# LN2's tile split in its natural layout and transposed by DMA, context and x issued from ScalarE's queue, and all five orders of work redrawn

## The chip, the core and the metric

One NeuronCore of a Trainium2 chip runs the whole program: TensorE (PE), VectorE (DVE), ScalarE (ACT), GpSimd (POOL) and SyncE (SP), which only issues DMAs here. The metric is the time of one execution on the device, in microseconds (us); smaller is better. The median of three runs of the kernel before is 334.3 us.

## The reference, cut to what matters

```python
x = x + cross_attention(layernorm(x), ctx, Wq, Wk, Wv, Wo, gq, gk)   # x: 8 x 128 x 256, ctx: 8 x 128 x 128
x = x + ffn(layernorm(x), gate, up, down)                            # 4-bit weights, MLP 2048
# attention: 16 heads of 128; q and k are RMS-normalised per head (1/sqrt of a mean of squares), then
#   softmax(q k^T / sqrt(128)) v, heads joined, times Wo
# ffn: gelu(x Wg^T) * (x Wu^T), times Wd^T; a weight is one of 16 values (a 4-bit code) times a block scale
```

The second layer norm, called LN2 below, takes 128 rows of the sum after attention, one batch at a time, and hands them to the feed-forward part.

## The kernel before, in words

**Precision.** Every product of 32-bit numbers is made of three fp16 products: each operand is split into a high part and the rest, `hi = fp16(a)` on ACT and `lo = fp16(a - hi)` on DVE, and PE adds hi*hi, hi*lo and lo*hi (function `three`).

**Stages.** Attention runs in 32 steps t, four for each of the 8 batches (four heads at a time). A step projects keys (`project_keys`) and queries, normalises them, makes the scores, the softmax, the weighted sum over the context (`mix`) and adds its heads to the output (`project_out`). Steps overlap: in one turn s of the loop, PE projects keys for t = s+3, queries for s+2, scores s+1, transposes softmax weights of s-1 and mixes s-3. The feed-forward part follows: 32 tiles u, each 12 products 512 wide (`gates_and_ups`) and, two tiles later, 12 products 256 wide (`downs`). Tiles 0 to 3 need LN2 of batches 0 to 3; tiles from u = 4 on need all eight batches.

**What sets the order.** Nothing is scheduled by a compiler. Each engine runs a list: the prologue (steps up to about t = 10) is written out call by call, then the loop `for s in range(LEAD, LAST)` repeats a list of guarded calls, then the feed-forward loop. Semaphores make a consumer wait, and an engine that waits holds everything behind it on its list.

**The roots.** 1/sqrt is a power on POOL. From step 7 on, `pair_roots(n)` takes the root for the keys of step n+2 and the queries of step n in one instruction (tile `roots`). It needs DVE's sums (`sum_keys`, `query_means`), and DVE's `keys_natural_high` needs its result.

**LN2 of batch b.** `add_attention` (DVE) closes the batch, DVE makes moments, POOL the root and the normalised tile xn2 (`xn` in the trace). PE transposes it (two products, `ln2_turn`), ACT writes the high part from PSUM (`ln2_high`), DVE the low part (`ln2_low`).

**DMA.** SP issues nearly all loads, the transposes of the keys (`turn_keys` on SP, one a step from t = 6) and of the context (`turn_ctx`). ACT issues the first two tiles of x and the gains gq and gk.

**Start.** The first product, `project_keys(0)`, needs the context of two batches (`ct_a`) and the first quarter of Wk (`wk0`), each split in two.

**Bank.** All transposes of keys and of softmax weights by PE share one PSUM bank, `T_BANK`; the next may start when ACT and DVE have emptied it.

## Time and profile before

| | |
|---|---|
| runs | 333.5, 334.3, 334.56 us; median 334.3 |
| profiled execution | 333.87 us, of which the span from the first to the last instruction is 332.1 us |
| PE, DVE, ACT, POOL busy | 95%, 78%, 68%, 66% of the span |
| granted TensorE clock | 1.000 over the span |

The 1.8 us between span and time lie before the first and after the last instruction. Attention fills the span up to about 207 us, the feed-forward part the rest. Rows name a tile by its PSUM or SBUF name without its number (`bank` is any PSUM bank) and a line of the kernel; `[0.25 <-DVE ffn L861]` behind a row says that the engine stood idle for 0.25 us before it, until that DVE instruction was done.

### The profile page before, as it was taken

Reading aid. Unit: us, or ns where it says so; the run is one execution under the profiler, and the core shown is the slowest. Engines: PE = TensorE matmul, PEld = TensorE weight load, DVE = VectorE, ACT = ScalarE, POOL = GpSimd, SP = SyncE. Lnnn points to the kernel's source line nnn. Section 1 sums busy time; section 2 is a strip of 40 time slices with the busy share of each in tenths; the row PEclk is TensorE's granted clock in tenths of the full one; section 3 lists DMA queues with packets and bytes.
Section 4 is the critical chain, followed back from the end, with each engine's and each line's share of the span. In section 5 each row is a group of like instructions: output and inputs, shape, how many; then the busy total and the mean of one; then the engine's idle time right before and its main releaser. Section 6 shows DMA issues by size and latency. Waiting matters only on the chain.

```text
span 332.1 us, 8225 instructions
## 1 busy us (share of the span) xinstructions
PE 313.9 (95%) x2972; PEld 227.6 (69%) x2972; DVE 258.5 (78%) x542; ACT 226.0 (68%) x557; POOL 218.3 (66%) x204
## 2 busy tenths in 40 slices
PE   0789999999999999999999999999999999999995
PEld 0478788878787878786878866655555566655554
DVE  2999999999989998999989877773578458733343
ACT  3889999899999999999999984242433244233221
POOL 1498999778779899797897994784055708540000
PEclk9999999999999999999999999999999999999999
DMA  7991068371745272425141400000000000000011
GB/s 204 379 336 49 2 75 179 89 156 34 160 96 118 66 156 46 102 47 100 35 112 34 65 2 0 3 1 0 2 0 2 0 0 2 0 2 1 0 65 63
DMA packets 39544, 23.07 MB, mean 69 GB/s; under 512 B 31441, under 2 KB 35665, under 8 KB 39377
## 3 DMA queue, kind: packets, MB, share of 16 engines
q1 hardware_dynamic: 38944, 22.29, 28.2%
q8 instruction: 24, 0.39, 0.5%
q10 hardware_dynamic: 560, 0.26, 0.3%
q14 instruction: 16, 0.12, 0.1%
HBM read 14.16 MB, written 1.05 MB: 46 GB/s over the span
## 4 chain that ended last, share of the span: by engine, by line
PE 56%; DVE 18%; POOL 12%; issue 7%; DMA 4%; SPq 1%; ACT 1%; DVEq 0%; ACTq 0%; POOLq 0%
PE bank L1218 17%; PE bank L1220 17%; PE bank L1219 17%; POOL roots L460 8%; DVE q_ring L895 3%; DVE bank L873 3%; DVE pt_ring L888 3%; DVE squares L903 3%; PE bank L1242 2%; DMA stage<-wv_t 2%; DMA gains<-gk 2%; PE bank L1266 2%; SPq L340 1%; POOL xn L472 1%; POOL q_sq_lo L445 1%
## 5 line engine op out<-in xcount | busy, mean ns | idle before, releaser
L606 ACT ACTIVATE prob<-bank,neg_top,roots 128x128 f32<-128x128 f32 x128 | 57.2, 472 | 0.0
L489 POOL TENSOR_TENSOR ffn<-stage,sc_hi 128x512 f16<-128x512 f16 (+1 forms) x30 | 32.5, 1103 | 37.3 <-DVE stage L966 37.3
L658 ACT ACTIVATE prob<-bank 128x512 f32<-128x512 f32 x32 | 19.1, 596 | 52.9 <-PE bank L1220 52.9
L460 POOL TENSOR_TENSOR roots<-squares,mhalf 128x8 f32<-128x8 f32 x23 | 43.6, 1895 | 16.4 <-DVE squares L918 14.8
L988 DVE SCALAR_TENSOR_TENSOR bank<-bank,prob 128x512 f32<-128x512 f32 x32 | 22.3, 698 | 35.3 <-ACT prob L658 35.2
L1218 PE MATMUL bank<-xt_hi,ffn 128*128 128x512 f16 x128 | 48.5, 379 | 0.0
L1219 PE MATMUL bank<-xt_lo,ffn 128*128 128x512 f16 x128 | 48.5, 379 | 0.0
L1220 PE MATMUL bank<-xt_hi,ffn 128*128 128x512 f16 x128 | 48.5, 379 | 0.0
L1218 PE MATMUL bank<-xt_hi,wq_hi 128*128 128x128 f16 x256 | 44.5, 219 | 0.9 <-DVE xt_lo L833 0.5
L1220 PE MATMUL bank<-xt_hi,wq_lo 128*128 128x128 f16 x256 | 44.5, 219 | 0.0
L1219 PE MATMUL bank<-xt_lo,wq_hi 128*128 128x128 f16 x256 | 44.5, 219 | 0.0
L669 ACT ACTIVATE pt_ring<-bank 128x512 f16<-128x512 f32 x32 | 19.1, 597 | 26.9 <-DVE bank L988 24.5
L1218 PE MATMUL bank<-m_hi,u_ring 128*128 128x256 f16 x128 | 34.9, 273 | 0.5 <-DVE u_ring L912 0.5
L1218 PE MATMUL bank<-ffn,pt_ring 128*128 128x256 f16 x128 | 34.9, 273 | 0.2 <-DVE pt_ring L994 0.2
L1219 PE MATMUL bank<-ffn,pt_ring 128*128 128x256 f16 x128 | 34.9, 273 | 0.0
L1220 PE MATMUL bank<-ffn,pt_ring 128*128 128x256 f16 x128 | 34.9, 273 | 0.0
L1220 PE MATMUL bank<-m_hi,u_ring 128*128 128x256 f16 x128 | 34.9, 273 | 0.0
L1219 PE MATMUL bank<-m_lo,u_ring 128*128 128x256 f16 x128 | 34.9, 273 | 0.0
L438 POOL TENSOR_TENSOR pn<-prob,rden 128x512 f32<-128x512 f32 x32 | 33.6, 1049 | 1.7 <-DVE rden L884 1.7
L445 POOL TENSOR_TENSOR q_sq_lo<-q_sq 128x512 f16<-128x512 f32 x32 | 33.4, 1042 | 1.0 <-ACT q_sq L637 0.7
L994 DVE TENSOR_TENSOR pt_ring<-bank,pt_ring 128x512 f16<-128x512 f32 x32 | 22.1, 690 | 13.0 <-ACT pt_ring L669 12.9
L489 POOL TENSOR_TENSOR ffn<-stage,sc_lo 128x512 f16<-128x512 f16 (+1 forms) x30 | 30.2, 1026 | 0.0
(116 smaller groups left out, 967.8 us busy)
## 6 DMA issues: line engine op xcount, KB each, us to landing
stage<-packed SPq DMA_DIRECT2D x8, 384.0 KB, 3.9
stage<-scales SPq DMA_DIRECT2D x64, 48.0 KB, 2.3
stage<-wq SPq DMA_DIRECT2D x4, 512.0 KB, 7.7
stage<-wo SPq DMA_DIRECT2D x2, 1024.0 KB, 11.3
stage<-wk SPq DMA_DIRECT2D x4, 256.0 KB, 6.1
stage<-wv_t SPq DMA_DIRECT2D x1, 1024.0 KB, 7.5
out<-x_sb SPq DMA_DIRECT2D x8, 128.0 KB, 1.8
x_sb<-x SPq DMA_DIRECT2D x1, 768.0 KB, 10.4
```

The lines of the kernel that those rows point to most:

```text
L438: nc.gpsimd.tensor_tensor(heads(pn[:, t % 2, :]), heads(prob[:, t % 2, :]), rden[:, t % 4, :].unsqueeze(2).broadcast_to([P, HG, T]), ALU.m ...
L445: nc.gpsimd.tensor_tensor(q_sq_lo[:, :], q_sq[:, :], q_sq_hi, ALU.subtract).then_inc(q_sq_split, 1)
L460: nc.gpsimd.tensor_tensor(roots[:, n % 4, :, :].rearrange("p w h -> p (w h)"), squares[:, n % 4, :, :].rearrange("p w h -> p (w h)"), mhal ...
L489: ins = nc.gpsimd.tensor_tensor(dst[:, :, k], mags[:, :, k], sc[:, k].unsqueeze(1).broadcast_to([P, 2, b - a]), ALU.mult)
L606: ins = nc.scalar.activation(prob[:, t % 2, h], S_BANK[t % 2][:, h], ACT.Exp, scale=query_part(roots, t)[:, i:i + 1], bias=neg_top[:, t % ...
L658: nc.scalar.activation(prob[:, u % 2, :], bank[GATE[u % 2]][:, :], ACT.Gelu_apprx_tanh, scale=1.0 / (S_F * S_X)).then_inc(gelued, 1)
L669: nc.scalar.activation(pt_ring[:, u % 2, 0, :], bank[UP[u % 2]][:, :], ACT.Copy).then_inc(h_hi, 1)
L988: nc.vector.scalar_tensor_tensor(out=up[:, :], in0=up[:, :], scalar=S_I / (S_F * S_X), in1=prob[:, u % 2, :], op0=ALU.mult, op1=ALU.mult). ...
L994: nc.vector.tensor_tensor(pt_ring[:, u % 2, 1, :], bank[UP[u % 2]][:, :], pt_ring[:, u % 2, 0, :], ALU.subtract).then_inc(h_lo, 1)
L1218: nc.tensor.matmul(dst, a_hi, b_hi, start=first, stop=False)
L1219: nc.tensor.matmul(dst, a_hi, b_lo, start=False, stop=False)
L1220: return nc.tensor.matmul(dst, a_lo, b_hi, start=False, stop=last)
```

## The change

1. LN2: the two PE transposes of a batch are gone. ACT and DVE split xn2 where it lies in SBUF into a new tile `xn2_parts` (high and low), and SP transposes both by one DMA into xt (`turn_ln2`, eight of them). The scale by 256 moves into the variance.
2. Issue: ACT's queue carries `ct_a`, then the first x tiles. The gains move to SP, behind two pieces of Wk. The other loads of SP change places: all of Wk, then all of Wq, then a context transpose, x, Wo, Wv. The transpose `turn_ctx(1, 0, 2)` comes last.
3. The lists of PE, DVE, ACT and POOL are new: other orders in the prologue, and in the loop other places and other turns for the small pieces.

```diff
@@ LN2
             def ln2_high(b):
-                act.wait_ge(ln2_turned, b + 1)
-                nc.scalar.activation(xt_hi[:, :, T * b:T * b + T], ln2_view(b), ACT.Copy,
-                                     scale=S_X).then_inc(ln2_hi, 1)
+                act.wait_ge(ln2_norm, b + 1)
+                need(act, ln2_landed, 16 * b)
+                nc.scalar.activation(xn2_parts[:, 0, :, :], ln2_view(), ACT.Copy).then_inc(ln2_hi, 1)
             def ln2_low(b):
                 dve.wait_ge(ln2_hi, b + 1)
-                nc.vector.scalar_tensor_tensor(out=xt_lo[:, :, cols], in0=ln2_view(b), scalar=S_X,
-                                               in1=xt_hi[:, :, cols], op0=ALU.mult,
-                                               op1=ALU.subtract).then_inc(ln2_lo, 1)
+                nc.vector.tensor_tensor(xn2_parts[:, 1, :, :], ln2_view(), xn2_parts[:, 0, :, :],
+                                        ALU.subtract).then_inc(ln2_lo, 1)
+            def turn_ln2(b):                                     # on SP
+                sp.wait_ge(ln2_lo, b + 1)
+                sp.dma_start_transpose(
+                    xt[:, :, :, T * b:T * b + T].rearrange("p w k t -> p (w k) t"),
+                    xn2_parts[:, :, :, :].rearrange("p w k f -> p (w k f)")).then_inc(ln2_landed, 16)
@@ gates_and_ups
                 if u == first_tile(1):
-                    pe.wait_ge(ln2_lo, B)
+                    pe.wait_ge(ln2_landed, 16 * B)
@@ SP's list
             load_wk(0)
+            load_wk(2)
+            load_gain(0)
+            load_gain(1)
+            load_wk(3)
             load_wk(1)
-            load_ct(0, 2)
...
-            turn_ctx(1, 0, 2)
...
             turn_ctx(0, 2, B)
             turn_ctx(1, 2, B)
+            turn_ctx(1, 0, 2)
@@ POOL's loop
             for s in range(LEAD, LAST):
-                if paired(s):
-                    pair_roots(s)
+                if batch_end(s - 8):
+                    ln2_norm_tile((s - 8) // NG)
...
-                if batch_end(s - 6):
-                    ln2_root((s - 6) // NG)
+                if paired(s + 2):
+                    pair_roots(s + 2)
```

**DVE's first rows.** Before, then with the change, from the start of DVE's list up to the low part of the first quarter of Wq (`wq_lo`); `ct_lo` and the first `wk_lo` are what the first product needs, `gains` is the instruction that waits for both gains.

```order
L810 BN_STATS stats<-x_sb 128x6 x2
L817 BN_AGGR mean_var<-stats 128x2 x2
L803 SCALAR_TENSOR_TENSOR gains<-gains 128x1
L839 SCALAR_TENSOR_TENSOR wk_lo<-stage,wk_hi 128x512
L823 TENSOR_SCALAR var_eps<-mean_var 128x2
L839 SCALAR_TENSOR_TENSOR wk_lo<-stage,wk_hi 128x512
L839 SCALAR_TENSOR_TENSOR ct_lo<-ffn,ct_hi 128x256
L827 TENSOR_SCALAR ffn<-x_sb,mean_var,rstd 128x256 x2
L839 SCALAR_TENSOR_TENSOR wq_lo<-stage,wq_hi 128x2x512
```

```order
L858 SCALAR_TENSOR_TENSOR ct_lo<-ffn,ct_hi 128x256
L858 SCALAR_TENSOR_TENSOR wk_lo<-stage,wk_hi 128x512
L829 BN_STATS stats<-x_sb 128x6 x2
L836 BN_AGGR mean_var<-stats 128x2 x2
L822 SCALAR_TENSOR_TENSOR gains<-gains 128x1
L842 TENSOR_SCALAR var_eps<-mean_var 128x2
L858 SCALAR_TENSOR_TENSOR wk_lo<-stage,wk_hi 128x512
L922 TENSOR_REDUCE squares<-k_sq 128x4
L846 TENSOR_SCALAR ffn<-x_sb,mean_var,rstd 128x256 x2
L858 SCALAR_TENSOR_TENSOR wk_lo<-stage,wk_hi 128x512
L873 TENSOR_TENSOR kn<-bank4,roots 128x512
L858 SCALAR_TENSOR_TENSOR wq_lo<-stage,wq_hi 128x2x512
```

The two rows that the first product needs have moved ahead of the wait for the gains, and the low part of Wq has moved behind two more rows.

**POOL around LN2 of batch 1, in the loop.** Before, then with the change, from one paired root (`roots`) on. `ln_small` is LN2's root, `xn` its normalised tile; `q_sq_lo`, `pn` and a piece of the weights (`ffn<-stage,sc_hi`) are the work of every turn.

```order
L466 TENSOR_TENSOR ln_small<-ln_small,mhalf 128x1
L460 TENSOR_TENSOR roots<-squares,mhalf 128x8
L472 TENSOR_SCALAR xn<-x_sb,ln_small 128x256
L445 TENSOR_TENSOR q_sq_lo<-q_sq 128x512
L438 TENSOR_TENSOR pn<-prob,rden 128x512
L489 TENSOR_TENSOR ffn<-stage,sc_hi 128x2x128
L460 TENSOR_TENSOR roots<-squares,mhalf 128x8
```

```order
L482 TENSOR_TENSOR ln_small<-ln_small,mhalf 128x1
L461 TENSOR_TENSOR q_sq_lo<-q_sq 128x512
L454 TENSOR_TENSOR pn<-prob,rden 128x512
L505 TENSOR_TENSOR ffn<-stage,sc_hi 128x2x128
L476 TENSOR_TENSOR roots<-squares,mhalf 128x8
L488 TENSOR_SCALAR xn<-x_sb,ln_small 128x256
L461 TENSOR_TENSOR q_sq_lo<-q_sq 128x512
L454 TENSOR_TENSOR pn<-prob,rden 128x512
L505 TENSOR_TENSOR ffn<-stage,sc_hi 128x2x128
L476 TENSOR_TENSOR roots<-squares,mhalf 128x8
```

LN2's root and its tile now stand a whole turn apart, and two turns later than before. For batches 1 and 2 the turn with `xn` still holds a piece of the weights; for batches 3 and 4 it holds none.

**DVE at the end of attention.** Before, then with the change, from the hiding of tile 1 (`bank1<-bank1,prob`) to the last `add_attention` (`x_sb<-bank6`). `u_ring` is the low part of the last mix, `xt_lo` and `xn2_parts` LN2's low part for batch 6, `pt_ring<-bank1` the low part of tile 1; `sign16`, `stage` and `sc_lo` decode weights.

```order
L988 SCALAR_TENSOR_TENSOR bank1<-bank1,prob 128x512
L943 SCALAR_TENSOR_TENSOR xt_lo<-bank7,xt_hi 128x2x128
L912 SCALAR_TENSOR_TENSOR u_ring<-bank3,u_ring 128x512
L957 TENSOR_SCALAR sign16<-code16 128x768
L960 TENSOR_SCALAR stage<-code16 128x768
L994 TENSOR_TENSOR pt_ring<-bank1,pt_ring 128x512
L966 TENSOR_TENSOR stage<-stage,sign16 128x768
L971 SCALAR_TENSOR_TENSOR sc_lo<-stage,sc_hi 128x768
L923 SCALAR_TENSOR_TENSOR x_sb<-bank6,x_sb 128x256
```

```order
L1005 SCALAR_TENSOR_TENSOR bank1<-bank1,prob 128x512
L931 SCALAR_TENSOR_TENSOR u_ring<-bank3,u_ring 128x512
L983 TENSOR_TENSOR stage<-stage,sign16 128x768
L1011 TENSOR_TENSOR pt_ring<-bank1,pt_ring 128x512
L974 TENSOR_SCALAR sign16<-code16 128x768
L977 TENSOR_SCALAR stage<-code16 128x768
L961 TENSOR_TENSOR xn2_parts<-xn2,xn2_parts 128x256
L983 TENSOR_TENSOR stage<-stage,sign16 128x768
L988 SCALAR_TENSOR_TENSOR sc_lo<-stage,sc_hi 128x768
L942 SCALAR_TENSOR_TENSOR x_sb<-bank6,x_sb 128x256
```

LN2's low part has gone from ahead of the last mix's low part to behind it, and one more decoding row (`stage<-stage,sign16`) has come in ahead of `add_attention`.

## Rows read from the trace of the kernel before

**Rows 1.** The page: busy tenths of the span's 40 slices of 8.3 us, and GB/s.

```profile
DVE  2999999999989998999989877773578458733343
...
GB/s 204 379 336 49 2 75 179 89 156 34 160 96 118 66 156 46 102 47 100 35 112 34 65 2 0 3 1 0 2 0 2 0 0 2 0 2 1 0 65 63
```

**Rows 2.** Timeline of PE, key projections: start, duration, instruction, [idle before, releaser].

```profile
122.03 0.39 PE L1218 MATMUL bank<-wk_hi,ct_hi 128*128 128x512 f16 x1
...
127.95 0.39 PE L1218 MATMUL bank<-wk_hi,ct_hi 128*128 128x512 f16 x1 [0.25 <-DVE ffn L861]
...
133.36 0.39 PE L1218 MATMUL bank<-wk_hi,ct_hi 128*128 128x512 f16 x1
```

**Rows 3.** Timeline of POOL, 119 to 128 us.

```profile
119.30 1.96 POOL L460 TENSOR_TENSOR roots<-squares,mhalf 128x8 f32<-128x8 f32 x1 [0.35 <-DVE squares L918]
121.25 1.22 POOL L472 TENSOR_SCALAR xn<-x_sb,ln_small 128x256 f32<-128x256 f32 x1
...
125.07 2.09 POOL L460 TENSOR_TENSOR roots<-squares,mhalf 128x8 f32<-128x8 f32 x1
```

**Rows 4.** Timeline of DVE, the turn after POOL's root at 119.30.

```profile
121.29 0.69 DVE L861 TENSOR_TENSOR ffn<-bank,roots 128x512 f32<-128x512 f32 x1 [0.70 <-POOL roots L460]
```

**Rows 5.** Timeline of PE, its first products.

```profile
9.00 0.59 PE L1218 MATMUL bank<-wk_hi,ct_hi 128*128 128x512 f16 x1 [9.00 <-DVE ct_lo L839]
9.38 0.63 PE L1219 MATMUL bank<-wk_lo,ct_hi 128*128 128x512 f16 x1
...
12.80 0.22 PE L1218 MATMUL bank<-xt_hi,wq_hi 128*128 128x128 f16 x1 [0.50 <-DVE xt_lo L833]
12.86 0.22 PE L1219 MATMUL bank<-xt_lo,wq_hi 128*128 128x128 f16 x1
```

**Rows 6.** Timelines of DVE, then of ACT, the first 10 us.

```profile
7.09 0.16 DVE L803 SCALAR_TENSOR_TENSOR gains<-gains 128x1 f32<-128x1 f32 x1 [0.44 <-DMA gains<-gk]
...
4.97 0.63 ACT L574 ACTIVATE wk_hi<-stage 128x512 f16<-128x512 f32 x1 [1.47 <-DMA stage<-wk]
...
8.93 1.06 ACT L574 ACTIVATE wq_hi<-stage 128x1024 f16<-128x1024 f32 x1 [1.53 <-DMA stage<-wq]
```

**Rows 7.** DMA issues: KB each, median us from issue to landing.

```profile
x_sb<-x ACTq DMA_DIRECT2D x1, 256.0 KB, 4.9
```

**Rows 8.** Timelines of PE, then of DVE, the end of attention.

```profile
183.11 0.38 PE L1218 MATMUL bank<-pt_ring,cx_hi 128*128 128x512 f16 x1 [0.35 <-DVE u_ring L912]
...
203.81 0.39 PE L1255 MATMUL bank<-ident,xn 128*128 128x128 f32 x2
204.04 0.27 PE L1218 MATMUL bank<-m_hi,u_ring 128*128 128x256 f16 x1
...
206.00 0.28 PE L1218 MATMUL bank<-m_hi,u_ring 128*128 128x256 f16 x1 [0.48 <-DVE u_ring L912]
...
204.92 0.42 DVE L943 SCALAR_TENSOR_TENSOR xt_lo<-bank,xt_hi 128x256 f16<-128x256 f32 x1 [1.53 <-ACT xt_hi L642]
...
205.86 0.35 DVE L957 TENSOR_SCALAR sign<-code 128x768 uint16<-128x768 uint16 x1
```

**Rows 9.** Timelines of PE, then of DVE, LN2 of the last batch.

```profile
211.65 0.50 PE L1255 MATMUL bank<-ident,xn 128*128 128x128 f32 x2
211.99 0.38 PE L1218 MATMUL bank<-xt_hi,ffn 128*128 128x512 f16 x1
...
215.89 0.38 PE L1218 MATMUL bank<-xt_hi,ffn 128*128 128x512 f16 x1
...
213.15 0.41 DVE L943 SCALAR_TENSOR_TENSOR xt_lo<-bank,xt_hi 128x256 f16<-128x256 f32 x1
```

**Rows 10.** The 26 transposes of keys by DMA, from their line.

```profile
DMA to landing us min/median/max: 3.0/3.1/4.5
```

**Rows 11.** Timelines of SP (first transpose of the later context) and PE (first mix).

```profile
43.53 1.21 SPq L340 DMA_TRANSPOSE cx_hi<-ct_hi  x1
...
40.35 0.38 PE L1218 MATMUL bank<-pt_ring,cx_hi 128*128 128x512 f16 x1
```

More of the change, by code:

```diff
@@ L129, in xattn_ffn @@
         xn2 = sb("xn2", [P, DIM], F32)
+        xn2_parts = sb("xn2_parts", [P, 2, KD, P], F16)
         CW = 3 * DIM
@@ L334, in load_ct, with load_gain @@
             def load_ct(a, b):
-                load("ct_b" if a else "ct_a", ct_f[:, T * a:T * b], ctx_t[:, T * a:T * b])
+                load("ct_b", ct_f[:, T * a:T * b], ctx_t[:, T * a:T * b])
+            def load_gain(n):
+                sp.dma_start(gains[:, n:n + 1], (gq, gk)[n]).then_inc(gains_in, 16)
             def turn_ctx(n, a, b):
@@ L401, in _ @@
                     load_scales(t // 3 - 2)
+                if t % NG == 1 and t >= 13:
+                    turn_ln2((t - 13) // NG)
+            for b in range((NS - 14) // NG + 1, B):
+                turn_ln2(b)
             out_v = out.rearrange("(b t) n -> t b n", t=T)
@@ L709, in _ @@
-            square_keys(5)
-            weights_high(0)
-            exponentials(2)
-            m_high(7)
-            keys_high(4)
-            square_queries(4)
+            square_keys(5)
+            split("ct_b")
+            m_high(3)
+            exponentials(2)
+            keys_high(4)
+            m_high(4)
+            square_queries(4)
+            m_high(5)
             queries_high(4)
             square_keys(6)
+            weights_high(1)
             ln_high(2)
-            weights_high(1)
+            m_high(6)
@@ L1003, in finish @@
                                                    op0=ALU.mult, op1=ALU.add).then_inc(y_done, 1)
+            split("ct_a")
+            split("wk0")
             ln_moments(0)
@@ L1032, in _ @@
+            keys_low(1)
+            queries_low(1)
+            normalise_keys(3)
+            ln_variances(1)
+            keys_low(2)
+            query_means(1)
+            row_tops(1)
+            split("wq3")
+            ln_moments(2)
+            row_sums(0)
+            negate_tops(1)
+            ln_means(2)
+            queries_low(2)
+            sum_keys(4)
+            m_low(0)
+            query_means(2)
             ln_moments(3)
-            ln_variances(1)
-            sum_keys(3)
@@ L1035, in _ @@
-            m_low(0)
-            row_tops(0)
+            keys_low(3)
+            normalise_keys(4)
             m_low(1)
-            negate_tops(0)
-            split("wq3")
-            query_means(1)
-            normalise_keys(3)
-            keys_low(2)
+            row_tops(2)
+            ln_variances(2)
+            queries_low(3)
+            weights_low(0)
+            negate_tops(2)
+            sum_keys(5)
             m_low(2)
-            queries_low(2)
-            row_tops(1)
@@ L1066, in _ @@
-            m_low(6)
-            normalise_keys(5)
-            row_sums(2)
-            m_low(7)
-            keys_low(4)
+            row_sums(1)
+            ln_low(1)
+            split("ct_b")
+            normalise_keys(5)
+            query_means(3)
+            keys_low(4)
+            m_low(4)
             row_tops(3)
@@ L1245, in m_product @@
                 ins.then_inc(m_prod, 1)
-            def ln2_turn(b):
-                pe.wait_ge(ln2_norm, b + 1)
-                need(pe, ln2_lo, b)
-                if b < B - 2:
-                    pe.wait_ge(exps, NG * b + 10)
-                else:
-                    pe.wait_ge(neg_topped, NS)
-                for k in range(KD):
-                    ins = nc.tensor.transpose(ln2_view(b)[:, k, :],
-                                              xn2[:, :].rearrange("p (f two) -> p two f", two=2)[:, k, :],
-                                              ident[:, :])
-                ins.then_inc(ln2_turned, 1)
             def turn_weights(t):
@@ L1472, in _ @@
             project_keys(9)
-            mix(3)
+            ln_turn(5)
             project_queries(8)
             sum_queries(7)
+            mix(3)
+            turn_weights(5)
+            project_out(2)
             score(7)
-            project_out(2)
-            turn_weights(5)
+            project_keys(10)
             ln_turn(6)
             mix(4)
-            project_keys(10)
             sum_queries(8)
@@ L1512, in _ @@
                     turn_weights(s - 1)
+                if valid(s - 2):
+                    mix(s - 2)
             for u in range(2, NU):
```

456 lines of the change are left out of this document (215 added, 241 removed).

## The prediction, made before the changed kernel ran

> **What bounds the kernel now.** I read the page's slices first, then the timelines of PE, POOL and DVE in one turn of the loop, then the start and the end of attention. PE is busy for 95% of the span, by the table above, and the slices show DVE at eight or nine tenths from the second slice to about 180 us [rows 1]. So two engines are near their limit at once in attention, and PE alone in the feed-forward part. Three stages differ in what would help.
>
> *Start.* PE stands idle for 9.00 us, until DVE has the low part of the context [rows 5]. That part was late because DVE, in its listed order, first waited for the gains, until 7.09 [rows 6].
>
> *Loop.* A turn can be read from one key projection on PE to the next: 127.95 to 133.36 is 5.41 us, 122.03 to 127.95 is 5.92, and in the longer one PE waits 0.25 us for DVE's normalised keys, although it has LN2's two transposes to do in it [rows 2]. Those keys wait for POOL: the root starts at 119.30, then LN2's xn takes 1.22 us of POOL, and the next root starts only at 125.07, with POOL never idle between [rows 3]. That is 5.77 us from root to root against the 5.41 of a plain turn. DVE in its turn waits 0.70 us for the root [rows 4]. The loop over DVE and POOL, not PE, sets the pace there, so PE's two transposes are hidden in these turns.
>
> *End of attention.* From 183 us on the loop has run out of key projections. PE shows three things of interest: 0.35 us of waiting at 183.11, the transposes at 203.81 (0.23 us to the next product at 204.04), and 0.48 us of waiting at 206.00 for the last mix's low part. That part was late because LN2's low part stood ahead of it on DVE and waited 1.53 us for ACT [rows 8]. Here PE has nothing to hide behind, and what goes is gained.
>
> **The change, part by part.** The sum is made against the profiled execution's 333.87 us; the median shown, 334.3, is 0.4 above it.
>
> *1. The start: gain 0.3, between a loss of 1.2 and a gain of 1.5.* Wk's first quarter is still first on SP, and ACT has it at 4.97 [rows 6]. The context is now first on ACT's queue. The first load on that queue before, twice as large, landed 4.9 us after its issue [rows 7], so the context lies at ACT by about 5.6 at the latest. With a split of about 0.6 us on ACT [rows 6] and as much on DVE behind the later of the two, the first product comes at 6.4 to 7.2 in place of 9.00. This is not a gain of two microseconds, for the queries' first product, at 12.80 before [rows 5], is next in need, and it needs Wq's first quarter. ACT had that at 8.93 [rows 6]. Now half a megabyte of Wk goes ahead of it on SP, and 128 KB of context no longer does: 384 KB net, at the 300 to 380 GB/s that the first and second slices suggest [rows 1] 1.0 to 1.3 us. Wq then lands near 10.1. With 1.06 us on ACT [rows 6], somewhat more on DVE and LN1's low part behind it, queries begin at 13.1 to 13.6, later than before by 0.3 to 0.8. Against that PE has a fourth key projection done by the first query sums (three products, about 0.65 us), and DVE no longer idles for the gains (0.44 us, [rows 6]). DVE is full from the second slice on [rows 1], so its idle time in the first ten microseconds is what the prologue can win. I carry 0.3. The lower bound is the first query projection at half pace and the two key transposes that now stand back to back on the one T_BANK; the upper one is the earlier first product less the later Wq.
>
> Which queue issues the context is weighed by a page. The row says only that a load on ACT's queue took 4.9 us with SP's loads beside it [rows 7]. The Trainium skill, "DMA: Bandwidth & Descriptors", section "Issuing engines are not separate DMA queues", states that loads of several issuers run on the same 16 engines and that a second issuer saves only its issue time. By that rule the context would land no sooner than its place among all bytes allows, and the first product would be at 7.2 and not at 6.4: the upper bound of this part would fall from 1.5 to 0.7. One row leaves both open; I keep 1.5 as the bound.
>
> *2. The loop: gain 0.9, between 0 and 1.8.* Four turns of the loop (batches 1 to 4) hold POOL's xn beside a piece of the weights and are longer by 0.36 us from root to root and by about 0.5 on PE (5.92 less 5.41, [rows 2, 3]): 2.0 us in all. In the new order batches 3 and 4 have no piece in that turn, so POOL needs 0.6 us less and the root is in time; batches 1 and 2 keep theirs. Also LN2's root and tile are a turn apart. I take 1.3 of the 2.0. What is given back: decoding on DVE has moved a turn against LN2's pieces. Two mask rows of 0.35 [rows 8] now meet LN2's low part (0.41, [rows 9]) behind the sums and ahead of the next keys, 1.1 us where DVE had 0.70 to spare [rows 4]; that is 0.4, once for each of the two chunks decoded in the loop, less what POOL's lateness hides. I take 0.4 off. The bounds are nothing gained (all of it given back) and both POOL turns and DVE's pieces hidden.
>
> *3. The end of attention: gain 1.25, between 0.6 and 1.4.* Two pairs of transposes in the PE-bound stretch go, 0.23 each [rows 8]; the 0.35 at 183.11 goes, since decoding now stands behind the mix's low part; of the 0.48 at 206.00, and the pipeline time around it (0.65 in starts), I take 0.45, for the last mix's low part is first in its turn. Sum 0.35 + 0.46 + 0.45.
>
> *4. The last LN2: loss 0.1, between a gain of 0.3 and a loss of 1.0.* PE loses its pair at 211.65, worth 0.34 to the next product at 211.99. But LN2 of batch 7 now goes over SP. DVE had its low part at 213.15 + 0.41 = 213.56 [rows 9], and tile u = 4, which needs all eight batches, began at 215.89 [rows 9]. One decoding row more stands ahead of `add_attention`, and the same DVE rows lie ahead, so against PE the low part comes at 213 to 213.5 in these times. A transpose of keys, twice as large, takes 3.0 us from issue to landing [rows 10]; a half-size one takes between half of that and all of it, 1.5 to 3.0, and I take 2.5, since the fixed part of an issue does not halve. It lands near 215.4. PE, without its pairs and its wait, is ready at about 214.9 on that scale, and waits 0.45. Net 0.34 - 0.45. The other seven transposes have a whole turn or more until use, and SP's wait for the low part holds up the next key transpose by a microsecond at most, with a turn in hand.
>
> Sum: 0.3 + 0.9 + 1.25 - 0.1 = 2.35. 333.87 - 2.35 = 331.5 for a profiled run, and 334.3 - 2.35, about **332.0**, for the median.
>
> **Rivals.** What can be told from no change is about 0.3%, 1.0 us.
>
> *A, it does nothing much (0.18).* The start brings nothing and DVE's decoding gives the loop's gain back: 1.25 - 0.1 less 0.3 to 0.6 for a stall in the prologue, 333.5 to 333.8. For it: DVE is at nine tenths throughout and has the same work [rows 1].
>
> *B, slower (0.11).* The first mix now waits for `turn_ctx(1, 0, 2)`, which stands behind the two transposes of the later context, each 1.21 us to issue [rows 11] and, by the nearest row, 3.0 to 4.5 us to land [rows 10]: about 7 us from the later context's low part to the mix. Before, that context was only ready at 43.53 while the mix ran at 40.35 [rows 11]. In the new lists its split is moved ahead and the mix back, past 3.5 us of products, to about 44. It decides if the split ends later than 37 us. DVE's new list has some 28 us of instructions up to and with it (most of its 63 others are passes over 512 columns of 0.6 to 0.7 us, as in [rows 4]), begins near 5.5 and idles for one to two: 35 to 36. Every microsecond later is one lost; two to four would give 334 to 336.
>
> *C, PE is cold at the queries (0.11).* The first three products start 0.38 us apart, those at 12.80 run at 0.06 [rows 5]; PE had been idle for 9 us, and at that width 0.38 is the pace of the 1.2 GHz level, though the granted clock reads 1.0 there. With its first product at 6.5 and the next at 10, PE has a second idle stretch, and 24 query products at twice 0.056 cost 1.3 us: 333.3, at the edge. The Trainium skill, "TensorE: Matmul & The Clock Gate", Part 1, says that an idle engine falls back to the lower level; no row here shows a fall back.
>
> *D, PE sets the pace everywhere (0.10).* If DVE's and POOL's extra work is hidden in every turn, the upper bounds of the four parts hold, 5.0 us together: 329.3.
>
> **How the numbers follow.** My forecast has 0.50, its own range 330.9 to 333.2. Faster by over 0.3%, below 333.3, are the forecast less its upper edge (0.48), half of C (0.06), D and a little of A: 0.66. Within 0.3% are most of A, the other half of C and the edge: 0.22. Slower is B with a little more: 0.12. The range goes from near D's time to B's lower half and leaves out half of each: 329.6 to 334.9.
>
> **What would show it.** First product at 6.4 to 7.2; first query product at 13 to 14. In the loop, key projections 5.9 us apart only in the turns of batches 1 and 2, about 5.4 elsewhere. No wait of PE near 183 and less than 0.2 for the last `project_out`. A wait of PE for the DMA xt<-xn_parts ahead of tile 4, 0 to 1.0 us. The prediction is wrong if the first mix waits for a DMA, if the turns stay at 5.9, or if the prologue's end has not moved.

## The result, and the profile after

The changed kernel is slower: 336.33 us median against 333.95 of before, each over 7 runs; the ratio is 1.007, with a 95% interval of 1.0052 to 1.0088. A second set of runs gave 336.64 and 1.0089 (1.0073 to 1.0105). The forecast was 332.0, with a range of 329.6 to 334.9. The profiled execution of the changed kernel took 338.01 us, the longest of the seven; so its trace shows 4.1 us more span where the medians differ by 2.4. About 1 us of that lies ahead of its first scores: they start at 20.49 us, in the trace of `after_again`, the same kernel run once more, at 19.48.

The page of the changed kernel: span, then busy time, share and instructions of each engine.

```profile
span 336.2 us, 8193 instructions
...
PE 315.4 (94%) x2956; PEld 226.5 (67%) x2956; DVE 265.6 (79%) x542; ACT 227.4 (68%) x557; POOL 221.1 (66%) x204
```

DVE has the same 542 instructions as before and is busy 265.6 us, where the table ahead of the prediction has 258.5. So seven microseconds came in on an engine that was at nine tenths already [rows 1], with no instruction added. The groups of instructions say where. First two of the changed kernel, then the same two of the kernel before: keys' low parts on DVE and paired roots on POOL, busy time, and mean ns of one.

```profile
L886 DVE TENSOR_TENSOR kn<-ffn,kn 128x512 f16<-128x512 f32 x26 | 22.9, 881 | 0.3 <-ACT kn L637 0.3
...
L476 POOL TENSOR_TENSOR roots<-squares,mhalf 128x8 f32<-128x8 f32 x23 | 39.3, 1707 | 17.3 <-DVE squares L937 16.3 <-DVE squares L922 1.0
```

```profile
L867 DVE TENSOR_TENSOR kn<-ffn,kn 128x512 f16<-128x512 f32 x26 | 18.3, 705 | 0.0
...
L460 POOL TENSOR_TENSOR roots<-squares,mhalf 128x8 f32<-128x8 f32 x23 | 43.6, 1895 | 16.4 <-DVE squares L918 14.8 <-DVE squares L903 1.5
```

The same subtraction takes 0.88 us in place of 0.71, and POOL's root 1.71 in place of 1.90. Nothing in their operands changed, only what the other engine does meanwhile. One turn of the changed kernel's loop shows it; timelines of DVE, then of POOL.

```profile
133.05 1.10 DVE L886 TENSOR_TENSOR kn<-ffn,kn 128x512 f16<-128x512 f32 x1
134.07 0.68 DVE L922 TENSOR_REDUCE squares<-k_sq 128x4 f32<-128x516 f32 x1
134.67 0.15 DVE L937 TENSOR_SCALAR squares<-bank 128x4 f32<-128x4 f32 x1
...
132.56 1.04 POOL L454 TENSOR_TENSOR pn<-prob,rden 128x512 f32<-128x512 f32 x1
133.56 1.12 POOL L505 TENSOR_TENSOR ffn<-stage,sc_hi 128x256 f16<-128x256 f16 x1
134.96 1.65 POOL L476 TENSOR_TENSOR roots<-squares,mhalf 128x8 f32<-128x8 f32 x1 [0.28 <-DVE squares L937]
```

`keys_part_low` reads two SBUF tiles. It begins while POOL normalises weights (`pn`), which also reads two, and takes 1.10 us; POOL's next piece takes 1.12 where it takes 0.67 undisturbed. Behind it stand the sum of keys and the query means, for which the root waits. Before, the low part stood behind them, beside the root.

PE's first products of the changed kernel, its timeline, answer to [rows 5]:

```profile
7.03 0.58 PE L1234 MATMUL bank<-wk_hi,ct_hi 128*128 128x512 f16 x1 [7.03 <-DVE wk_lo L858]
...
10.53 1.11 PE L1246 MATMUL bank<-ident,ffn 128*128 128x128 f32 x4 [2.06 <-DVE ffn L846]
...
14.85 0.31 PE L1234 MATMUL bank<-xt,wq_hi 128*128 128x128 f16 x1
14.96 0.31 PE L1235 MATMUL bank<-xt,wq_hi 128*128 128x128 f16 x1
...
23.27 0.30 PE L1278 MATMUL bank<-ident,kn 128*128 128x128 f32 x1 [1.50 <-DVE k_ring L926]
```

The first product is 2 us earlier, as forecast, but PE then waits 2.06 us, and 1.50 us at the second of two key transposes that follow each other on `T_BANK`. In this trace the first 14 of the 24 query products start 0.11 us apart, where they started 0.06 apart before. That pace doesn't belong to the change: in `after_again` they start 0.06 apart from the first on.

```profile
14.57 0.22 PE L1234 MATMUL bank<-xt,wq_hi 128*128 128x128 f16 x1
14.63 0.22 PE L1235 MATMUL bank<-xt,wq_hi 128*128 128x128 f16 x1
```

What both traces share is the key projections ahead of the queries: their products start 0.43 us apart, as they do before until 11.9 us, where later ones start 0.22 apart. I call this the half pace.

A turn of the loop, answering to [rows 2], and tile u = 4, answering to [rows 9], in PE's timeline:

```profile
114.56 0.39 PE L1234 MATMUL bank<-wk_hi,ct_hi 128*128 128x512 f16 x1 [0.63 <-DVE ffn L880]
...
120.60 0.39 PE L1234 MATMUL bank<-wk_hi,ct_hi 128*128 128x512 f16 x1 [0.61 <-DVE ffn L880]
...
126.24 0.39 PE L1234 MATMUL bank<-wk_hi,ct_hi 128*128 128x512 f16 x1 [0.20 <-DVE ffn L880]
...
209.49 0.28 PE L1234 MATMUL bank<-m_hi,u_ring 128*128 128x256 f16 x1
...
219.98 0.38 PE L1234 MATMUL bank<-xt,ffn 128*128 128x512 f16 x1 [0.77 <-DMA xt<-xn_parts]
```

PE waits for DVE's normalised keys (the projections are 6.04 and 5.64 us apart here): 2.5 us in six turns between 75 and 181 us, where it was 1.2 us in four before. And it waits 0.77 us for the last transpose. Eight traces, each of one execution, cut at four events on PE (starts, us):

```
kernel                 key proj. 12  key proj. 31  last project_out  tile 4    span
before                     73.11        177.97         206.00        215.89    332.1
after                      75.36        181.80         209.49        219.98    336.2
after_again                74.33        180.70         208.23        218.71    334.9
ln2_alone                  72.43        178.28         206.60        217.74    333.9
swap                       74.21        178.48         205.45        215.93    332.1
old_start_swap             73.05        177.51         204.47        214.97    331.2
mix_first                  73.36        175.13         201.97        212.46    328.6
new_start_mix_first        73.57        175.45         202.30        212.78    329.0
```

Against before, the changed kernel lost in the start (1.2 to 2.2 us), 1.5 between key projections 12 and 31 (106.4 for 104.9), and 0.6 from the last `project_out` to tile 4; it won 0.3 to 0.5 in between.

### The profile page after: what moved, and what is told of

Its sections match the earlier page's. It is cut to its first block, busy times and chain, and to the rows that moved or that the text cites. A ratio compares the mean times of both kernels' runs of the same rounds, so it can differ in the third digit from the quotient of the medians.

```text
span 336.2 us, 8193 instructions
## 1 busy us (share of the span) xinstructions
PE 315.4 (94%) x2956; PEld 226.5 (67%) x2956; DVE 265.6 (79%) x542; ACT 227.4 (68%) x557; POOL 221.1 (66%) x204
## 3 DMA queue, kind: packets, MB, share of 16 engines
HBM read 14.16 MB, written 1.05 MB: 45 GB/s over the span
## 4 chain that ended last, share of the span: by engine, by line
PE 57%; DVE 23%; POOL 8%; issue 6%; ACT 3%; DMA 2%; DVEq 0%; POOLq 0%; ACTq 0%
PE bank L1234 18%; PE bank L1236 17%; PE bank L1235 17%; POOL roots L476 5%; DVE kn L886 4%; DVE q_ring L914 4%; DVE bank L892 3%; DVE squares L922 2%; PE bank L1269 2%; DMA ffn<-ctx_t 1%; DVE pt_ring L907 1%; POOL q_sq_lo L461 1%; POOL xn L488 1%; DVE m_lo L863 1%; POOL pn L454 1%
## 5 line engine op out<-in xcount | busy, mean ns | idle before, releaser
L505 POOL TENSOR_TENSOR ffn<-stage,sc_hi 128x512 f16<-128x512 f16 (+1 forms) x30 | 33.3, 1130 | 37.2 <-DVE stage L983 37.2
L476 POOL TENSOR_TENSOR roots<-squares,mhalf 128x8 f32<-128x8 f32 x23 | 39.3, 1707 | 17.3 <-DVE squares L937 16.3
L1234 PE MATMUL bank<-xt,ffn 128*128 128x512 f16 x128 | 48.5, 379 | 0.8 <-DMA xt<-xn_parts 0.8
L1235 PE MATMUL bank<-xt,ffn 128*128 128x512 f16 x128 | 48.5, 379 | 0.0
L1236 PE MATMUL bank<-xt,ffn 128*128 128x512 f16 x128 | 48.5, 379 | 0.0
L1234 PE MATMUL bank<-xt,wq_hi 128*128 128x128 f16 x256 | 45.2, 221 | 0.4 <-DVE q_ring L914 0.3
L1235 PE MATMUL bank<-xt,wq_hi 128*128 128x128 f16 x256 | 45.1, 221 | 0.0
L1236 PE MATMUL bank<-xt,wq_lo 128*128 128x128 f16 x256 | 45.1, 220 | 0.0
L454 POOL TENSOR_TENSOR pn<-prob,rden 128x512 f32<-128x512 f32 x32 | 35.5, 1109 | 1.3 <-DVE rden L903 1.3
L505 POOL TENSOR_TENSOR ffn<-stage,sc_lo 128x512 f16<-128x512 f16 (+1 forms) x30 | 32.3, 1097 | 0.0
## 6 DMA issues: line engine op xcount, KB each, us to landing
stage<-wv_t SPq DMA_DIRECT2D x1, 1024.0 KB, 10.8
```

The costliest lines, as they stand in the source:

```text
L454: nc.gpsimd.tensor_tensor(heads(pn[:, t % 2, :]), heads(prob[:, t % 2, :]), rden[:, t % 4, :].unsqueeze(2).broadcast_to([P, HG, T]), ALU.m ...
L476: nc.gpsimd.tensor_tensor(roots[:, n % 4, :, :].rearrange("p w h -> p (w h)"), squares[:, n % 4, :, :].rearrange("p w h -> p (w h)"), mhal ...
L505: ins = nc.gpsimd.tensor_tensor(dst[:, :, k], mags[:, :, k], sc[:, k].unsqueeze(1).broadcast_to([P, 2, b - a]), ALU.mult)
L1234: nc.tensor.matmul(dst, a_hi, b_hi, start=first, stop=False)
L1235: nc.tensor.matmul(dst, a_hi, b_lo, start=False, stop=False)
L1236: return nc.tensor.matmul(dst, a_lo, b_hi, start=False, stop=last)
```

## The experiments

**The ring.** To see what a turn hangs on, I followed one key bank around: key projection on PE, its square on ACT, `sum_keys` and `query_means` on DVE, the paired root on POOL, `keys_natural_high` on DVE, which frees the bank for the next projection. Means over turns 13 to 29, us; the pieces add up to the period:

```
kernel       proj.+square  wait+sum    ->root  root  ->natural  natural  ->proj.  period
before           1.46     0.31+0.68     0.35   1.93    0.03      0.69     0.09     5.54
after            1.47     0.53+0.68     0.34   1.69    0.15      0.68     0.09     5.63
swap             1.46     0.31+0.68     0.26   1.97    0.08      0.69     0.06     5.51
mix_first        1.46     0.22+0.68     0.33   1.70    0.14      0.68     0.16     5.37
```

What the change wins at the root (0.24) it gives back at the sum, which now waits behind the slowed low part (0.22), and at the wait for the root's result (0.12).

**after_again**, the changed kernel once more. 

> The changed kernel once more, on the chip on which the next ones run. Every theory expects 335.5 to 338 us, as in its first seven runs; in the trace the chain from root to root again about 5.6 us (root 1.70, keys to query means 3.50), and the 26 low parts of the keys about 0.88 us each where they took 0.70 before.

 Measured: 336.64 us; root 1.70, low parts 0.86. As expected.

**partlow_late.** In DVE's loop of the changed kernel:

```
-                if valid(s + 3):
-                    keys_part_low(s + 3)
                 if valid(s + 4):
                     sum_keys(s + 4)
                 if valid(s + 2):
                     query_means(s + 2)
+                if valid(s + 3):
+                    keys_part_low(s + 3)
```

> DVE's keys_part_low is moved behind sum_keys and query_means, so that it lies over POOL's root and not ahead of it; nothing else. Theory 1 (the loop is a chain: root on POOL, then DVE from the keys to the query means, then the next root): 0.8 us leave DVE's part of the chain, the root goes from 1.70 back to 1.9, so the chain would be 5.0 us and PE's own 5.26 sets the pace: 19 turns by 0.3 to 0.35, so about 6 us less than the changed kernel, 330 to 332. Theory 2 (DVE is simply full, and only the time that the low part loses beside POOL counts): 0.2 us by 20 turns, 4 us less, 332 to 333. Theory 3 (POOL's late turns with the norm of LN2 set the pace): no change, 335 to 337.

 Measured: 340.15 us, 1.0200 (1.0182 to 1.0218), slower than all three theories had it. The waits of DVE, then of PE, from 75 to 181 us (us in total, times, longest):

```profile
DVE squares L922 <- ACT k_sq L642: 4.2, 18, 0.4
DVE squares L937 <- PE bank L1357: 3.0, 18, 0.2
...
PE bank L1269 <- DVE pt_ring L907: 1.5, 4, 0.4
```

The time taken out of DVE's part of the ring became waiting for ACT's squares and PE's query sums, the root was at 1.98 again, and `weights_low`, now 0.7 us later, held PE's next transposes. My theory 1 left out that ACT's square lies in the ring, and who waits for what is pushed back.

**before_short.** The mirror in the kernel before: `weights_low` behind `query_means`. 

> The kernel before, with DVE's weights_low moved behind query_means (out of the stretch between two roots); nothing else. Theory 1 (chain): 0.68 us leave DVE's part of a chain of 5.52, PE's 5.3 sets the pace: 19 turns by about 0.2, 4 us less than before, 329.5 to 331; the first mixes could wait 0.1 more for the low part of the weights. Theory 2 (DVE full) and theory 3 (POOL's turns): 333.5 to 334.5, no change, since DVE's and POOL's work is the same.

 Measured: 338.17 us, 1.0134 (1.0117 to 1.0150). The same: DVE waits 4.7 us for ACT's squares in its trace, and PE up to 1.0 us for keys. Besides, the keys' normalisation comes 0.55 us behind the root's end, where it was 0.03: `weights_low` now stands between. Both fail theory 1 in its simple form: a gap in DVE's list is no gain unless what follows is ready.

**swap.** `keys_part_low` and `weights_low` change places in the changed kernel, as they stood before:

```
                 if valid(s + 1):
                     negate_tops(s + 1)
-                if valid(s + 3):
-                    keys_part_low(s + 3)
+                if valid(s - 1):
+                    weights_low(s - 1)
...
+                if valid(s + 3):
+                    keys_part_low(s + 3)
```

> In the changed kernel keys_part_low and weights_low change places on DVE, as they stood before: weights_low ahead of sum_keys, keys_part_low behind query_means. Theory 1 (chain): the segment loses 0.12 us and what follows 0.1, the root gains 0.2: about 0 to 1.5 us less than the changed kernel, 335 to 336. Theory 2 (DVE full, contention counts): the low part is back at 0.69, 4 us less, 332 to 333. Theory 3 (POOL's late turns): no change.

 Measured: 335.17 us, 1.0040 (1.0026 to 1.0053), 1.5 us under the changed kernel: the upper edge of theory 1. Low parts are at 0.72, roots at 1.93. This place alone is more than half of the loss (1.0089 to 1.0040).

**ln2_alone.** Only LN2 is changed, in the orders and loads of before. 

> The kernel before with all its orders and loads, and LN2 alone changed: split in natural layout, transposed by a DMA, PE's transposes gone. Theory 1 (the loop is paced by the ring from one key projection to the next over ACT, DVE and POOL, so PE's transposes there cost nothing): only the end counts, two pairs by 0.23 us and the last by 0.34 off, about 0.8 us of waiting for the last DMA ahead of tile 4 on: 333.3 to 334.3, no change to speak of. Theory 2 (the change of LN2 is itself what costs, since SP's queue holds key transposes behind a waiting LN2 transpose): 335 to 336. Theory 3 (the sum as it was predicted for loop and end): 332 to 332.5.

 Measured: 336.41 us, 1.0078 (1.0048 to 1.0107): as much slower as the whole change. The size is near theory 2's, but not its cause: between 75 and 181 us PE waits for no key transpose in its trace. In the turn with LN2 (PE, DVE, POOL):

```profile
127.77 0.39 PE L1228 MATMUL bank<-wk_hi,ct_hi 128*128 128x512 f16 x1 [0.73 <-DVE ffn L873]
...
123.98 0.42 DVE L954 TENSOR_TENSOR xn_parts<-xn,xn_parts 128x256 f16<-128x256 f32 x1
124.32 0.15 DVE L930 TENSOR_SCALAR squares<-bank 128x4 f32<-128x4 f32 x1
124.39 1.09 DVE L879 TENSOR_TENSOR kn<-ffn,kn 128x512 f16<-128x512 f32 x1
...
124.01 0.92 POOL L501 TENSOR_TENSOR ffn<-stage,sc_hi 128x256 f16<-128x256 f16 x1
124.89 2.09 POOL L472 TENSOR_TENSOR roots<-squares,mhalf 128x8 f32<-128x8 f32 x1
...
217.74 0.38 PE L1228 MATMUL bank<-xt,ffn 128*128 128x512 f16 x1 [1.42 <-DMA xt<-xn_parts]
```

LN2's low part used to read a PSUM bank; now it reads two SBUF tiles, POOL's piece beside it takes 0.92 in place of 0.67, and the root, which waits for that piece (the query means were done at 124.47), and the next keys come 0.25 later: 6.17 us from projection to projection where it was 5.92 [rows 2], in each of the four turns. PE's transposes there were indeed free, and nothing was gained by their going. At tile 4, PE waits 1.42 us for the last transpose; from the last `project_out` to tile 4 it is 11.14 us for 9.89. So LN2 by DMA costs about 2.4 us by itself in the orders of before, and the rest of the change, as it was made, earned nothing on top.

**old_start_swap.** `swap`, with the loads and the prologue lists of before on all queues. 

> The kernel of the run named swap (335.2 us), with the loads and the prologue's orders of before on all queues and engines, so that what stays of the change is LN2 by DMA and the loop's and the end's orders. If the new start costs what the traces show at the twelfth key projection (74.2 against 72.8 to 73.1 us), the time is 1.2 to 1.4 us under swap, 333.7 to 334.2. If the start's delay is taken up later, or if swap's rest is in the loop, it stays at 335.

 Measured: 333.21 us, 0.9974 (0.9959 to 0.9990), 2.0 under `swap`: the new start costs that much, somewhat more than expected. (Their two traces differ by 1.2 us at key projection 12; the profiled execution of `swap` was its fastest, 1.2 under its median.) Here LN2 by DMA and the new loop and end beat the kernel before, by 0.3%.

**warm.** Idle PE is given products of zeros:

```
+            for n in range(48):
+                nc.tensor.matmul(M_BANK[0][:, 0:P], zeros[:, :], zeros[:, :], start=True, stop=True)
             project_keys(0)
+            for n in range(20):
+                nc.tensor.matmul(M_BANK[0][:, 0:P], zeros[:, :], zeros[:, :], start=True, stop=True)
             ln_turn(0)
```

> The changed kernel, with 48 products of zeros on PE ahead of its first projection and 20 behind it, into a bank that is written anew later; they compute nothing that is used. The first products then find PE at work. Theory cold (PE at half pace from 7 to 16.4 us is what makes the new start late): the stretch 10.5 to 16.4 shrinks by up to 3 us, of which 1 to 2 should come through: 334.6 to 335.6 against 336.6. Theory DVE (DVE is full from 9 us on and sets the prologue's pace): 336 to 337, no change.

 Measured: 335.97 us, 1.0059 (1.0037 to 1.0080). The products of its first key projections start 0.22 us apart where both traces of the changed kernel have 0.43, and its first queries come at 13.36 (14.57 in `after_again`); they are 0.06 us apart, as in `after_again` without the zeros. The time is 0.7 under the changed kernel, and the intervals overlap. So a part, at most, of the start's cost is the half pace.

**start_clear.** `swap`, with three instructions of DVE's prologue moved back one to three places: the variances of two LN1 pairs, and the later context's split. 

> As swap (335.2 us, with the new start), but three instructions of DVE's prologue are moved one to three places back in its list, off the POOL instructions beside which they took 0.64, 0.98 and 1.70 us in the trace of swap: the variances of LN1's second and third pair (0.15 each where nothing is beside them) and the split of the later context (0.95 before). Theory contention (DVE is full from 18 us on, and a pass over SBUF alone waits for the end of POOL's): up to 2.0 us less on DVE, 1 to 1.5 us of it in the time, 333.7 to 334.3. Theory cold (PE's half pace up to 16 us and Wq's later landing are what the new start costs): no change, 335 to 335.5.

 Measured: 334.07 us, 1.0007 (0.9991 to 1.0023), 1.1 under `swap`; the two intervals just fail to touch. Timeline of `swap` on DVE, with what POOL ran, and then the same three of `start_clear`, with one wait that is new:

```profile
23.16 0.64 DVE L842 TENSOR_SCALAR var_eps<-mean_var 128x2 f32<-128x2 f32 x1
31.99 0.98 DVE L842 TENSOR_SCALAR var_eps<-mean_var 128x2 f32<-128x2 f32 x1
36.40 1.70 DVE L858 SCALAR_TENSOR_TENSOR ct_lo<-ffn,ct_hi 128x768 f16<-128x768 f32 x1
...
31.91 1.03 POOL L461 TENSOR_TENSOR q_sq_lo<-q_sq 128x512 f16<-128x512 f32 x1
36.24 1.04 POOL L454 TENSOR_TENSOR pn<-prob,rden 128x512 f32<-128x512 f32 x1 [0.25 <-DVE rden L903]
```

```profile
24.59 0.16 DVE L842 TENSOR_SCALAR var_eps<-mean_var 128x2 f32<-128x2 f32 x1
33.65 0.16 DVE L842 TENSOR_SCALAR var_eps<-mean_var 128x2 f32<-128x2 f32 x1
36.84 0.69 DVE L873 TENSOR_TENSOR kn<-bank,roots 128x512 f32<-128x512 f32 x1 [0.78 <-POOL roots L465]
38.12 1.05 DVE L858 SCALAR_TENSOR_TENSOR ct_lo<-ffn,ct_hi 128x768 f16<-128x768 f32 x1
```

An instruction on two columns took 0.98 us: it ended when POOL's pass, begun 0.08 earlier, ended. Moved off, it takes 0.16. The three take 1.95 us less, but 0.78 of it returns as DVE's new wait for the keys' root at 36 us. PE's wait of 1.50 us on `T_BANK` is still there, at 22.69.

**loads_alone.** The kernel before with the loads' issue alone changed (context first on ACT's queue, gains on SP). 

> The kernel before with its loads' issue alone changed: the context first on ACT's queue and x behind it, the gains on SP behind Wk's first quarter. DVE's list still begins with x's moments, which landed at 6.3 us behind the context where it was 5.6. Theory arrivals (the start hangs on when loads land): x's moments 0.7 later, the gains 0.4 earlier, the context 1.5 earlier; the first product at 8.5 to 9 and the end unchanged within 0.5, 333.5 to 334.5. Rival (a page's rule that a second queue gives no bandwidth, and x pays for it): 334.5 to 335.

 Measured: 333.56 us, 0.9993 (0.9982 to 1.0004): no change, and not the rival's 334.5 to 335. Its first product is at 9.02 all the same. The context landed at 5.1 us where it was 6.9, but ACT's list still splits Wk's second quarter first (at 7.18), so the context's split came at 7.72, later than before (7.00). So the run doesn't show what an earlier context is worth.

**mix_first** and **before_mix_first.** One exchange on DVE, behind the query means: `mix_low`, which reads a PSUM bank and one SBUF tile, goes ahead of `keys_part_low`. The idea came from two turns of the kernel before (DVE, then POOL):

```profile
113.83 0.42 DVE L928 BATCH_NORM_STATS2 ln_raw<-x_sb 128x6 f32<-128x256 f32 x1
114.16 0.68 DVE L867 TENSOR_TENSOR kn<-ffn,kn 128x512 f16<-128x512 f32 x1
119.07 0.68 DVE L867 TENSOR_TENSOR kn<-ffn,kn 128x512 f16<-128x512 f32 x1
...
114.06 1.64 POOL L460 TENSOR_TENSOR roots<-squares,mhalf 128x8 f32<-128x8 f32 x1 [0.82 <-DVE squares L918]
```

Where the low part began 0.1 us behind the root's start, the root took 1.64 and the low part 0.68. Where it began 0.23 ahead (119.07), the root at 119.30 took 1.96 [rows 3]. Over 14 traces, of the 148 roots that started while `keys_part_low` ran none took under 1.95 us (mean 1.99), and the 99 that started under `weights_low` or `mix_low` took 1.65 in the mean.

```
                 if batch_end(s - 5):
                     ln2_moments((s - 5) // NG)
+                if valid(s - 3):
+                    mix_low(s - 3)
                 if valid(s + 2):
                     keys_part_low(s + 2)
...
-                if valid(s - 3):
-                    mix_low(s - 3)
```

> As old_start_swap (333.2 us), but DVE's mix_low (which reads a PSUM bank and one SBUF tile) comes ahead of keys_part_low (which reads two SBUF tiles), directly behind query_means. Theory start-first (a root on POOL takes 1.64 us when it starts ahead of DVE's keys_part_low and about 1.95 when that has just begun, as the rows of before and after have it): the roots go from 1.97 to 1.64 us, the ring from 5.51 to about 5.2, and PE's own 5.27 sets the pace: 17 to 19 turns by 0.2, 3 to 4 us less, 329.3 to 330.3. Theory overlap (a root is slow by as much as it shares with keys_part_low, whichever starts first): roots stay at 1.9, 332.5 to 333.5, no change.

 

> The kernel before with the same one exchange, mix_low ahead of keys_part_low on DVE. Theory start-first: three of four roots go from about 1.95 to 1.64, the ring from 5.54 to 5.3: 17 to 19 turns by 0.15 to 0.25, 330 to 331.5. Theory overlap: 333.5 to 334.5, no change.

 Measured: `mix_first` (on `old_start_swap`) 331.05 us, 0.9912 (0.9887 to 0.9937); `before_mix_first` 331.14 us, 0.9913 (0.9891 to 0.9935). The theory start-first holds for both; the second is within its size, the first wins 2.2 us where 3 to 4 were expected, since its period is 5.37 and not PE's 5.27. Timelines of the latter:

```profile
124.08 0.68 DVE L912 SCALAR_TENSOR_TENSOR u_ring<-bank,u_ring 128x512 f16<-128x512 f32 x1
124.67 0.68 DVE L867 TENSOR_TENSOR kn<-ffn,kn 128x512 f16<-128x512 f32 x1
...
124.30 1.65 POOL L460 TENSOR_TENSOR roots<-squares,mhalf 128x8 f32<-128x8 f32 x1
```

This one exchange in the kernel before gives 2.6 us, which is more than any part of the change gives.

**old_start_swap_early** and **last_by_pe**, for the wait ahead of tile 4. The first takes the last batch's sum and moments on DVE ahead of a chunk's scales; the second transposes the last batch's LN2 on PE as before. 

> As old_start_swap, and DVE takes the last batch's attention sum and LN2's moments ahead of the last chunk's scales (0.95 us), so that the last transpose is issued about 0.9 us earlier. If PE's wait ahead of tile 4 (0.77 us in the trace of the changed kernel) hangs on that DMA alone, 0.7 to 0.8 us under old_start_swap; if the scales that are now late hold up the weights of tile 4, nothing or worse.

 

> As old_start_swap (333.2 us), but LN2 of the last batch alone is transposed by PE as before; the other seven stay with the DMA. Theory DMA (the wait of 0.8 us ahead of tile 4 hangs on the last transpose): PE takes 0.34 us for its two transposes and waits no more: 0.4 to 0.5 us less, 332.6 to 332.9. Rival (another step, such as the weights of that tile, is as late): no change, and PE waits for that ahead of tile 4.

 Measured: 333.43 (0.9963 to 1.0003) and 333.47 us (0.9969 to 1.0007), beside 333.21 of `old_start_swap`: nothing gained. The ten runs of each spread over 2.5 to 2.9 us, so the time alone can't tell 0.5 us; the traces say where it stays. From the last `project_out` to tile 4 it is 10.50 us in `old_start_swap`, 10.30 in the first and 10.68 in the second. In `last_by_pe` PE waits for POOL instead, as the rival had it:

```profile
211.98 0.39 PE L1284 MATMUL bank<-ident,xn 128*128 128x128 f32 x1 [0.63 <-POOL xn L490]
```

In the other PE still waits 0.58 us for the DMA: the scales ran beside POOL's root of LN2, which took 1.22 us for 0.56, and not the weights but the transpose was late again. The DMA was the last in a row of late steps, not the one late step.

**new_start_mix_first.** The changed kernel with its new start, `start_clear`'s three moves, `swap` and `mix_first`. 

> As start_clear, with mix_low ahead of keys_part_low as in mix_first: the changed kernel with its new start and five of DVE's instructions moved. If the three prices found (1.5 for the place of keys_part_low, 2.2 for mix_low first, 1 to 1.5 for the start) add up: 331.5 to 332.2, 4.5 to 5 us under the changed kernel. If they overlap: 332.5 to 333.5.

 Measured: 331.39 us, 0.9927 (0.9899 to 0.9954). The prices add up. Repaired at these places, the change is 5 us faster than as it was made, and level with `before_mix_first`.

## Why the prediction was wrong

*The common step that failed.* Durations of moved instructions were taken from where they stood before, and the new places of DVE's low parts stood in no term of the sum. For PE the durations hold (379 ns for 512 columns in both kernels); they don't for DVE and POOL, where the cost of an instruction over SBUF alone depends on what the other engine runs at its start. The Trainium skill, "SBUF — State Buffer", section "Who interferes with whom", states that a DVE instruction with two SBUF inputs contends with a GpSimd instruction that reads SBUF, and that the one that issues second waits. The rows agree where DVE starts under POOL's pass (a low part of 1.10 us for 0.68, a split of 1.70 for 1.05) and where a root starts under a low part (1.99 for 1.64). They don't where the low part starts 0.1 us behind the root: by that rule it would wait, and it took 0.68. The rule speaks against this change, and I did not weigh it.

*1. Start, forecast +0.3: lost 2.0* (`swap` against `old_start_swap`). First product at 7.03 was right (6.4 to 7.2), and so was Wq's landing (10.8 and 10.0 us in the two traces of the changed kernel, for 10.1); the 300 to 380 GB/s were read off the second and third slices of [rows 1], not the first and second. That DVE's idle time is what the prologue can win was the failing step: the wait for the gains went, and in `after_again` the first scores start at 19.48, before at 19.60. The loss comes behind them, where passes beside POOL's took about 2 us more on a full DVE, and clearing three of them gave back 1.1 of the time. Rival C had the half pace (products 512 wide 0.43 us apart), at no more than 0.7, but put it in the wrong place: it is in the key projections in every trace with the new start but that of `warm`, and in the queries only in some. They began at 14.85 and 14.57, later than the 13 to 14 forecast. The passes and the half pace add to 1.8 of the 2.0 if they don't overlap, which was not tried. The wait on `T_BANK`, 1.50 us and none there before, I had in the lower bound alone; no run takes it out by itself, so its share is open. Which queue issues the context is not settled by `loads_alone`. The Trainium skill, "DMA: Bandwidth & Descriptors", section "Issuing engines are not separate DMA queues", states that loads of several issuers run on the same 16 engines; by it I had the first product at 7.2, and the two traces, 7.03 and 6.89, lie nearer to that than to 6.4.

*2. Loop, forecast a gain of 0.9: lost 1.5.* The step that failed is what I let the loop give back: only decoding on DVE, 0.4 us. That `keys_part_low` now stands ahead of the sums, in the place of `weights_low`, and so beside POOL's passes, was put at nothing. Taken back alone (`swap`), it is worth 1.5 us of the time; in the traces, 104.3 us between key projections 12 and 31 for 106.4, where before has 104.9. So without that move the loop gains 0.6 of the 0.9. The mechanism that I forecast then shows. Timeline of POOL in `swap`, the turns of batches 1 and 3:

```profile
109.40 1.96 POOL L476 TENSOR_TENSOR roots<-squares,mhalf 128x8 f32<-128x8 f32 x1 [0.31 <-DVE squares L937]
111.36 1.39 POOL L488 TENSOR_SCALAR xn<-x_sb,ln_small 128x256 f32<-128x256 f32 x1
115.35 2.10 POOL L476 TENSOR_TENSOR roots<-squares,mhalf 128x8 f32<-128x8 f32 x1
...
153.86 1.96 POOL L476 TENSOR_TENSOR roots<-squares,mhalf 128x8 f32<-128x8 f32 x1 [0.31 <-DVE squares L937]
155.81 1.22 POOL L488 TENSOR_SCALAR xn<-x_sb,ln_small 128x256 f32<-128x256 f32 x1
159.27 1.96 POOL L476 TENSOR_TENSOR roots<-squares,mhalf 128x8 f32<-128x8 f32 x1 [0.23 <-DVE squares L937]
```

With a piece of the weights in the turn it is 5.95 us from root to root and POOL has no idle time; without one it is 5.41, and POOL waits for DVE. So POOL being late with xn was read rightly [rows 3], and `ln2_alone` agrees: its turn grows by 0.25 us, which is what POOL's piece grows by. In the changed kernel as made, the four turns with LN2 still take 5.96 to 6.10 us, and six plain ones between 5.6 and 6.1. The cost that I did take, decoding against LN2, can't be told apart in the rows.

*3. End, forecast a gain of 1.25: gained 0.3 to 0.5*, and 1.1 once `keys_part_low` is back at its place (26.97 us from key projection 31 to the last `project_out` in `swap`, 28.03 before). The mechanism was right: PE's wait of 0.48 at the last `project_out` is gone (the row at 209.49 above has none). The size nearly held only with `keys_part_low` back; in the changed kernel, PE waits 0.25 us at 194.74 for `weights_low`, which my sum had not.

*4. Last LN2, forecast a loss of 0.1: lost 0.6.* The transpose lands 2.4 us after its issue, where I took 2.5. But PE's 0.77 us of waiting was 0.45 by my sum, since LN2's low part stands behind `hidden_low` on DVE and took 0.65 beside POOL's pieces, where I had 0.41. And of the 0.34 for PE's own pair only 0.17 came (0.77 less the 0.60 lost):

```profile
216.03 0.69 DVE L1011 TENSOR_TENSOR pt_ring<-bank,pt_ring 128x512 f16<-128x512 f32 x1 [0.41 <-ACT pt_ring L688]
216.64 0.65 DVE L961 TENSOR_TENSOR xn_parts<-xn,xn_parts 128x256 f16<-128x256 f32 x1
```

*Rivals.* B fell: the first mix waited for no DMA. D fell, and A had the right direction for the loop without its reason. The outcome, slower, had 0.12 in my text through B, by another mechanism than the true one.

## What to carry to other kernels

Where two engines slow each other over SBUF, as DVE and POOL do here, ask of each moved instruction what the other engine runs when it starts, and put instructions that read PSUM at the moment at which the other must begin. Follow a buffer around its ring before taking work out of a list: time taken out gains only if the next step's inputs are ready, and what is pushed back has a waiter of its own. A transpose moved off PE is worth nothing in a stage that DVE and POOL pace, and it may turn a PSUM operand into an SBUF one that costs more.

## What was not expected of the hardware

- A root on POOL over 8 columns takes 1.64 us, and from 0.1 us after its start on it does not slow DVE: a `keys_part_low` that begins then takes 0.68, as if alone, while 1.5 us of the root are still to run. In the sixteen traces, 127 low parts began during such a root, and all took 0.67 to 0.69.
- A DVE instruction on two columns of one SBUF tile (0.16 us) took up to 0.98 beside POOL's pass over 512.
- The profile's row of the granted clock reads 9 tenths or more in every slice that has PE at work, while products 512 wide started 0.43 us apart until about 14 us in both traces of the changed kernel, and 0.22 apart afterwards; after the products of zeros it was 0.22 from the first on. How long the half pace lasts differs between executions of one kernel: in one trace it reached into the queries (0.11 us apart until 16.4 us), in the other not (0.06 apart from 14.57 on).
